# Graph attention block with residual and layer norm: an earlier second weight, a patterned warm-up, later Gram products and a row-seeded last tile

## The edit

Chunk 0 of the second weight (GRAV) is loaded right behind the first chunk of x, its products for group 0 are issued ahead of chunk 1 of the first projection, into four spare banks (two of them the Gram banks), and its later chunks are waited for one by one. The first chunk of x is loaded and rounded in halves. The warm-up is 3 products of zeros that exist from the start and 15 of two alternating values, in place of 16 products of zeros that VectorE writes. The Gram products stand one or more projection blocks later in the queue. The last tile's banks are seeded from x in rows, split into high and low parts, with the identity as the stationary operand. Of the layer norm of the last two tiles, some small operations move from VectorE and GpSimd to ScalarE, and some normalisations and aggregations stand earlier.

```diff
-        SPARE = {("z", 0, GRAV, 0): aux[:, :], ("z", 0, GRAV, 1): cross_T[:, :, :].rearrange("p t n -> p (t n)")}
+        SPARE = {("z", 0, GRAV, 0): aux[:, :], ("z", 0, GRAV, 1): cross_T[:, :, :].rearrange("p t n -> p (t n)"),
+                 ("z", 0, GRAV, 2): gram_banks[:, 0, :], ("z", 0, GRAV, 3): gram_banks[:, 1, :]}
...
-            for c in range(DC):
+            for half, cols_ in enumerate(HALVES):
+                sp.dma_start(stage[XT_SLOT[0]][:, 0, cols_], xT[0, 0][:, cols_]).then_inc(first_h_loaded[half], 16)
+            load(W_SLOT[GRAV], 0, wT_grav[0])
+            for c in range(1, DC):
                 load(XT_SLOT[0], c, xT[0, c])
-                if c > 0:
-                    load(W_SLOT[LANG], c, wT_lang[c])
-            for c in range(DC):
+                load(W_SLOT[LANG], c, wT_lang[c])
+            for c in range(1, DC):
                 load(W_SLOT[GRAV], c, wT_grav[c])
...
+            def warm_up(zero, rippled):
+                zero_weights = nc.const_aps.tensor(0.0, (P, P), F32).bitcast(F32R)
+                zero_rows = nc.const_aps.tensor(0.0, (P, 2 * P), F32).bitcast(F32R)
+                for _ in range(zero):
+                    pe.matmul(gram[:, 0, :, :], zero_weights, zero_rows, start=True, stop=True)
+                pe.wait_ge(ripple_ready, 2)
+                rows_ = ripple[:, :, :].rearrange("p n s -> p (n s)")
+                for _ in range(rippled):
+                    pe.matmul(gram[:, 0, :, :], rows_[:, 0:P], rows_, start=True, stop=True)
...
+            def z_ahead(g, w):
+                for n in range(3):
+                    if n != 1:
+                        pe.wait_ge((w_hi_ready if n == 0 else w_lo_ready)[w], 1)
+                    for j in range(DC):
+                        z_products(g, w, j, 0, (n,))
...
+                    if c == 0:
+                        z_ahead(g, GRAV)
...
-                if j == 0:
-                    pe.wait_ge(w_lo_ready[w], DC)
-                    pe.wait_ge(h_lo_ready[g], DC)
...
+                for c in range(1 if (g, w) == (0, GRAV) else 0, DC):
+                    if j == 0:
+                        pe.wait_ge(w_lo_ready[w], c + 1)
+                        pe.wait_ge(h_lo_ready[g], c + 1)
+                    last = z_products(g, w, j, c)
...
-                for i in range((cols_.stop - cols_.start) // P):
-                    for n, a in enumerate((hT_hi, hT_lo)):
-                        pe.matmul(bank(name)[:, i * P:(i + 1) * P], a[g][:, first + i, tile], ident_r[:, :],
-                                  start=(i == 0 and n == 0), stop=False, skip_group_check=True)
+                for n, part in enumerate((last_rows_hi, last_rows_lo)):
+                    pe.matmul(bank(name), ident_r[:, :], part[:, cols_], start=(n == 0), stop=False,
+                              skip_group_check=True)
...
-            warm_up(16)
+            warm_up(3, 15)
             z_first()
-            z_job(0, GRAV, 0)
+            for j in range(DC):
+                z_job(0, GRAV, j)
+            z_job(1, LANG, 0)
             grams(0, LANG)
-            z_job(0, GRAV, 1)
-            z_job(0, GRAV, 2)
-            z_job(0, GRAV, 3)
-            z_job(1, LANG, 0)
+            z_job(1, LANG, 1)
             grams(0, GRAV)
-            z_job(1, LANG, 1)
+            z_job(1, LANG, 2)
             cross_transposes(0)
-            z_job(1, LANG, 2)
             z_job(1, LANG, 3)
             z_job(1, GRAV, 0)
+            z_job(1, GRAV, 1)
             grams(1, LANG)
             spread(0)
-            z_job(1, GRAV, 1)
             z_job(1, GRAV, 2)
...
+            def add_eps_to_last():
+                i = GROUPS * TILES - 1
+                act.wait_ge(consts, 10)
+                act.wait_ge(stats_ready, i + 1)
+                act.activation(stats[:, i, 0, 2:3], stats[:, i, 0, 2:3], ACT.Identity,
+                               bias=eps_mass[:, :]).then_inc(eps_added, 1)
...
             v_part(("v", 1, 3, 0))
-            normalise(0, 3)
-            v_part(("v", 1, 3, 1))
-            normalise(1, 0)
+            v_part(("v", 1, 3, 1))
             normalise(1, 1)
+            late_minus_mean()
+            add_eps_to_last()
+            late_shift()
             normalise(1, 2)
...
+            aggregate(1, 2)
             v_part(("v", 1, 3, 1))
-            aggregate(1, 2)
-            late_variance(1, 2)
             half_statistics(0)
             half_statistics(1)
-            add_eps_to_last()
             aggregate(1, 3)
```

More of the change, by code:

```diff
@@ L58, in adj_resnorm @@
         spread_ps = aux[:, :].rearrange("p (t w m) -> p t w m", w=2, m=N)
-        SPARE = {("z", 0, GRAV, 0): aux[:, :], ("z", 0, GRAV, 1): cross_T[:, :, :].rearrange("p t n -> p (t n)")}
+        gram_banks = gram[:, :, :, :].rearrange("p (b t) w n -> p b (t w n)", b=2)
+        SPARE = {("z", 0, GRAV, 0): aux[:, :], ("z", 0, GRAV, 1): cross_T[:, :, :].rearrange("p t n -> p (t n)"),
+                 ("z", 0, GRAV, 2): gram_banks[:, 0, :], ("z", 0, GRAV, 3): gram_banks[:, 1, :]}
         assert all(RING <= JOB[name] < RING + len(SPARE) for name in SPARE)
@@ L72, in adj_resnorm @@
         v_hi, v_lo = w_hi[GRAV], w_lo[GRAV]
-        zeros = sb("zeros", [P, 2 * P], F32R)
+        last_rows_hi, last_rows_lo = zT[LANG][:, 0, 0, :], zT[LANG][:, 0, 1, :]
+        ripple = sb("ripple", [P, P, 2], F32R)
         ident = sb("ident", [P, P])
@@ L87, in adj_resnorm @@
         ln_eps = sb("ln_eps", [P, 1])
+        eps_mass = sb("eps_mass", [P, 1])
         table_probe = sb("table_probe", [P, 1])
@@ L123, in adj_resnorm @@
         stage_loaded = [[sem(f"stage_loaded{i}_{c}") for c in range(DC)] for i in range(4)]
-        first_loaded = [sem(f"first_loaded{h}") for h in range(2)]
-        first_hi_ready = sem("first_hi_ready")
+        first_w_loaded = [sem(f"first_w_loaded{h}") for h in range(2)]
+        first_h_loaded = [sem(f"first_h_loaded{h}") for h in range(2)]
+        first_w_hi_ready = sem("first_w_hi_ready")
+        first_h_hi_ready = sem("first_h_hi_ready")
         rows_loaded = [sem(f"rows_loaded{g}") for g in range(GROUPS)]
@@ L132, in adj_resnorm @@
         h_lo_ready = [sem(f"h_lo_ready{g}") for g in range(GROUPS)]
-        zeros_ready = sem("zeros_ready")
+        ripple_ready = sem("ripple_ready")
+        last_rows_hi_ready = sem("last_rows_hi_ready")
+        last_rows_lo_ready = sem("last_rows_lo_ready")
         consts = sem("consts")
@@ L240, in _ @@
             sp.wait_ge(h_lo_ready[1], DC)
-            sp.dma_start(rows[1][:, 0:LAST[1], :],
-                         x_rows[1, 0:LAST[1]].rearrange("t p d -> p t d")).then_inc(rows_loaded[1], 16)
+            sp.dma_start(rows[1][:, :, :], x_rows[1].rearrange("t p d -> p t d")).then_inc(rows_loaded[1], 16)
             for g in range(GROUPS):
@@ L261, in _ @@
             pool.memset(ln_eps[:, :], EPS_LN).then_inc(consts, 1)
+            pool.memset(eps_mass[:, :], EPS_LN * D).then_inc(consts, 1)
             pool.memset(least_sum[:, :, :], EPS_DEG).then_inc(consts, 1)
@@ L264, in _ @@
             pool.memset(kT_lo[:, :, :].bitcast(F32), 0.0).then_inc(consts, 1)
-            pool.wait_ge(consts, 8)
+            pool.wait_ge(consts, 9)
             pool.affine_select(out=ident[:, :], in_=ident[:, :], compare_op=ALU.not_equal, fill=1.0,
@@ L269, in _ @@
             pool.tensor_scalar(not_eye[:, :], ident_own[:, :], -1.0, 1.0, ALU.mult, ALU.add).then_inc(consts, 1)
-            pool.wait_ge(consts, 10)
+            pool.wait_ge(consts, 11)
             pool.wait_ge(small_loaded, 64)
@@ L305, in shifts @@
                                    ALU.mult).then_inc(shift_ready, 1)
-            for i in range(LATE):
+            for i in range(LATE + 1):
                 pool.wait_ge(moments_ready, i + 1)
@@ L311, in _ @@
                 inverse_root(i, var_eps[:, i:i + 1])
[L312 to L318, removed]
+                if i < LATE:
+                    minus_means(i)
+                    shifts(i)
             pool.wait_ge(moments_ready, LATE + 2)
@@ L336, in split3, with z_products @@
                 return last
[L338 to L341, removed]
+            def warm_up(zero, rippled):
[7 more added lines that the diff above has]
+                    pe.matmul(gram[:, 0, :, :], rows_[:, 0:P], rows_, start=True, stop=True)
+            def z_products(g, w, j, c, ns=range(3)):
+                operands = ((w_hi, hT_hi), (w_hi, hT_lo), (w_lo, hT_hi))
+                for n in ns:
+                    a, b = operands[n]
+                    last = pe.matmul(bank(("z", g, w, j)), a[w][:, c, j * P:(j + 1) * P], b[g][:, c, :],
+                                     start=(c == 0 and n == 0), stop=(c == DC - 1 and n == 2))
+                return last
+            def z_ahead(g, w):
[4 more added lines that the diff above has]
+                        z_products(g, w, j, 0, (n,))
             def z_first():
@@ L346, in z_first, with product @@
```

(165 more changed lines are left out.)

11 lines of the change are left out of this document (removed).

## The computation

```python
z_l = einsum('bnd,ed->bne', h, W_lang)
z_g = einsum('bnd,ed->bne', h, W_grav)
v   = einsum('bnd,ed->bne', h, W_V)
zn  = z_l / maximum(norm(z_l), EPS)
A_l = maximum(einsum('bnd,bmd->bnm', zn, zn), 0) * not_eye
d2  = maximum(sq + sq.T - 2 * einsum('bnd,bmd->bnm', z_g, z_g), 0)   # sq = sum(z_g * z_g)
A_g = exp(-d2 / (2 * sigma * sigma)) * not_eye
K   = w_l * row_stochastic(A_l * adj) + (1 - w_l) * row_stochastic(A_g * adj)
x   = layernorm(x + einsum('bne,de->bnd', einsum('bnm,bmd->bnd', K, v), W_O))
```

## The kernel as it stood

| quantity | value |
| --- | --- |
| time, median of 3 (lowest to highest) | 111.57 us (111.33 to 111.92) |
| profiled execution, own time | 111.19 us |
| its span (core 7, the slowest; cores 106.1 to 109.7) | 109.7 us |
| TensorE busy | 100.8 us, 92% of the span |
| VectorE busy | 69.3 us, 63% |
| ScalarE busy | 45.1 us, 41% |
| GpSimd busy | 17.4 us, 16% |
| granted TensorE clock, lowest and highest core | 0.967 (core 5), 0.998 (core 4) |
| HBM read, written | 8.16 MB, 2.10 MB |

### Profiler output for the unedited kernel

The page is one execution under the profiler, slowest core; times in us unless marked ns, Lnnn a source line. Parts: engine busy times, 40 slices in busy tenths (PEclk is TensorE's granted clock), DMA queues, the critical chain, the costliest instruction groups (busy, mean ns, idle before and its releaser), DMA issues.

```text
span 109.7 us, 1710 instructions; the slowest of 8 cores (106.1 to 109.7 us)
## 1 busy us (share of the span) xinstructions
PE 100.8 (92%) x483; PEld 85.0 (78%) x483; DVE 69.3 (63%) x150; ACT 45.1 (41%) x87; POOL 17.4 (16%) x55
## 2 busy tenths in 40 slices
PE   4948999999999999999999999999999999999910
PEld 4816788889888888889888898888888888888900
DVE  0019994497497643897627933594736888576870
ACT  2223281668766532222272322722226034529660
POOL 6000020000020000028000000009000004337550
PEclk9999999999999999999999999999999999999995
DMA  0899999997470000000000000000000000021655
GB/s 11 151 313 314 239 314 276 334 352 244 143 274 25 0 0 0 6 0 0 0 0 0 0 0 0 6 0 3 0 0 0 0 0 0 6 99 56 231 191 191
DMA packets 6280, 10.36 MB, mean 94 GB/s; under 512 B 1024, under 2 KB 1536, under 8 KB 6272
## 3 DMA queue, kind: packets, MB, share of 16 engines
q1 hardware_dynamic: 5840, 9.87, 29.5%
q10 hardware_dynamic: 432, 0.39, 1.2%
HBM read 8.16 MB, written 2.10 MB: 94 GB/s over the span
## 4 chain that ended last, share of the span: by engine, by line
PE 86%; DMA 6%; DVE 2%; issue 1%; POOLq 1%; ACTq 0%; ACT 0%; DVEq 0%
PE ring L335 35%; PE ring L400 20%; PE ring L358 10%; PE gram L443 7%; DMA stage<-wT_lang 6%; PE ring L431 4%; PE cross_T L335 3%; PE aux L335 2%; PE ring L365 2%; PE aux L464 1%; PE aux L473 1%; PE cross_T L454 1%; POOLq L43 1%; DVE stage L845 0%; DVE stats L806 0%
## 5 line engine op out<-in xcount | busy, mean ns | idle before, releaser
L335 PE MATMUL ring<-hT_hi,w_hi 128*128 128x512 f32 x40 | 15.6, 391 | 0.0
L335 PE MATMUL ring<-hT_lo,w_hi 128*128 128x512 f32 x40 | 15.6, 389 | 0.0
L335 PE MATMUL ring<-hT_hi,w_lo 128*128 128x512 f32 x40 | 15.6, 389 | 0.0
L540 ACT ACTIVATE zT<-ring 128x512 fp32r<-128x512 f32 x14 | 8.4, 598 | 16.8 <-PE ring L335 13.3
L540 ACT ACTIVATE w_hi<-ring 128x512 fp32r<-128x512 f32 (+1 forms) x13 | 7.3, 564 | 19.1 <-PE ring L400 11.9
L683 DVE TENSOR_TENSOR w_lo<-ring,w_hi 128x512 fp32r<-128x512 f32 (+1 forms) x13 | 8.4, 650 | 10.5 <-ACT w_hi L540 10.4
L683 DVE TENSOR_TENSOR zT<-ring,zT 128x512 fp32r<-128x512 f32 x14 | 9.5, 689 | 8.3 <-ACT zT L540 8.2
L400 PE MATMUL ring<-w_hi,hT_hi 128*128 128x512 f32 (+1 forms) x36 | 13.2, 368 | 0.0
L400 PE MATMUL ring<-w_hi,hT_lo 128*128 128x512 f32 (+1 forms) x36 | 13.2, 367 | 0.0
L400 PE MATMUL ring<-w_lo,hT_hi 128*128 128x512 f32 (+1 forms) x36 | 13.2, 365 | 0.0
L687 DVE TENSOR_TENSOR w_lo<-stage,w_hi 128x512 fp32r<-128x512 f32 x16 | 10.5, 694 | 0.9 <-ACT w_hi L532 0.9
(11 more groups left out here) (129 smaller groups left out, 180.2 us busy)
## 6 DMA issues: line engine op xcount, KB each, us to landing
stage<-xT SPq DMA_DIRECT2D x8, 256.0 KB, 8.9
out<-stage SPq DMA_DIRECT2D x7, 256.0 KB, 2.1
stage<-wT_grav SPq DMA_DIRECT2D x4, 256.0 KB, 8.8
stage<-w_v SPq DMA_DIRECT2D x4, 256.0 KB, 6.8
stage<-wT_o SPq DMA_DIRECT2D x4, 256.0 KB, 7.2
stage<-x SPq DMA_DIRECT2D x1, 1024.0 KB, 10.5
stage<-wT_lang SPq DMA_DIRECT2D x3, 256.0 KB, 7.3
stage<-x SPq DMA_DIRECT2D x1, 768.0 KB, 6.7
```

Of the source, the lines that this page charges most:

```text
L335: last = pe.matmul(psum, a, b, start=(n == 1), stop=(n == 3 * len(pairs)))
L540: act.activation(dst, bank(name), ACT.Copy).then_inc(hi_written, 1)
```

## Measured

New time over old: 0.959, so faster.

The kernel after the change takes 106.77 us (median of 6 runs, 106.52 to 108.31), against 111.34 us for the kernel before in the same runs: a ratio of 0.959, with a 95% interval of 0.955 to 0.964.

The account below looks back on a forecast made before the run. TensorE on the slowest core was taken to bound the kernel. Gains of 0.5 (start), 1.4 (clock) and 0.5 us (tail) made 2.4 us, less 0.3 us for handovers: 111.6 - 2.1 = 109.5 us, range 107.8 to 111.2 us.

Parts of the forecast that it names:

- the start, 0.5 us: First products on core 7: smaller first transfers may bring the first weight's second half 0.5 us sooner.
- the idle time behind the warm-up stays: Start of TensorE's work: the idle time between warm-up and real products was expected to remain; no gain counted.
- the 2.8 us at 1.2 GHz: Core 7 from 8.75 us: 34 matmuls take 10.56 us, the slow clock costing 2.8 us; half, 1.4 us, counted as gain.
- the tail: Last statistics: VectorE loses an aggregation and the late variance, about 0.4 us, and a 0.14 us addition: 0.5 us gained.
- the middle: Between start and end: the Gram products move, same in number, with operands early enough; no gain or loss.
- The second weight ahead: Twelve products, 2.7 us of work, put ahead of core 5's 2.33 us wait for the second weight, taking it away.
- I expect little: Warm-up before the first real products: its pattern was expected to bring little; no size was given.
- The strongest way to a slower time: Second weight's earlier transfer and split starve a core, its clock falls: 2.5 us lost, 113 us; slower overall had chance 0.07.
- new handovers between engines: Whole kernel: an estimated 0.3 us cost, taken off the summed gain of 2.4 us.

## Review

### Why the gain was twice the forecast

**The main cause.** The kernel is bound by TensorE from its first real product to the last 6 us, so it gains what the start gains. On the slowest core TensorE was through the first projection at 22.03 us before and at 20.30 us after, with 2.72 us of work on the second weight already done: 4.45 us of the 4.5 us between the profiled spans. The greater part comes from one edit, the first chunk of x in two transfers of 128 KB in place of one of 256 KB. Put alone into the kernel before, with the rounding and the first products in halves too, it gave 108.05 us against 111.2 us (ratio 0.976, 0.968 to 0.983). With only the transfer made whole again in the changed kernel, 110.44 us were left (ratio 0.991, 0.987 to 0.995), less than a quarter of the gain. With the two transfers the second half of the first weight is rounded from 5.3 us in the mean of the cores, without them from 7.1 to 7.4 us. The real products then follow the warm-up, which ends near 5.3 us, within 0.8 us. That is where the second gain lies: before, six of the eight cores, which were kept waiting for these operands, ran their next products at the 1.2 GHz level, 1.91 to 2.01 us for four, and on the slowest core this cost 2.8 us.

**The right direction and bound.** The forecast of a faster kernel, bound by TensorE, with the gain at the start, was right.

**The step that failed: the start, 0.5 us, and "the idle time behind the warm-up stays".** Between the slowest core before and the slowest after, TensorE's steady work begins at 5.96 us in place of 8.75 us. Two products, 0.45 us of work, had been done by then before, so this is worth 2.3 us, where 0.5 us was counted. The weight's second half came 2.1 us sooner in the mean, and 3.3 us on core 7 (8.31 to 5.03 us). The idle time did not stay. On core 7 it had been 1.5 us and 0.71 us with two slow products between; after the change there is none. Why two transfers of half the size land so much sooner was not measured. By 1.9 us SyncE had issued loads of 512 KB before and 256 KB after. At the 151 GB/s that the profile before shows from 2.7 to 5.5 us the difference is an estimated 1.7 us, at the 313 GB/s of the next 2.7 us an estimated 0.8 us: a great part of the 2.1 us may be the bytes alone. The Trainium skill, "DMA: Bandwidth & Descriptors", section "Queues, rings and completion order", says that each DMA engine takes turns between the queues packet by packet; by that rule smaller packets on one queue leave more to the other, which carries the weight. The profile agrees so far as the packets under 2 KB rise from 1,536 to 1,808; no run here shows the turns.

**The term that was too small: the 2.8 us at 1.2 GHz, of which half, 1.4 us, was counted.** On the slowest core 34 products took 2.8 us more than at full pace before; after the change the first 60 take 0.7 us more (14.34 us against 60 times 0.227 us). So 2.1 us came back. It hung on the late operands: with the halves alone in the kernel before, no core took more than 1.17 us for the first four products of the low part of x. The Trainium skill, "TensorE: Matmul & The Clock Gate", section "What's actually happening", has it that throttled is the default state and "activity releases the throttle". The traces agree on core 7, where four products took 1.91 us behind the idle stretches and 1.07 us later in unbroken work. But idle time did not always cost pace: before the change core 3 idled 1.59 us in the first products and took 1.17 us for the next four. The forecast treated the sooner operands and the clock as two gains; they are one cause. With the tail's 0.4 us and the 0.4 us lost in the middle (both below) the two make up the 4.5 us.

**The second weight ahead: right to be counted, at the wrong wait.** It was credited with taking away a wait of 2.33 us for the second weight, which only core 5 had. With the sooner start, TensorE would instead wait up to 1.67 us for the second chunk of the first projection, and the twelve products fill that. Without them the changed kernel took 108.17 us (ratio 0.974, 0.968 to 0.980), 1.6 us by the ratios (0.974 - 0.959 = 0.015).

**The pattern of the warm-up: "I expect little" was wrong in kind.** Alone on the kernel before it gave nothing (ratio 1.003, 0.999 to 1.007). With zeros in its place the changed kernel took 119.21 us (ratio 1.072, 1.067 to 1.077), because the granted clock fell to 0.81 between 10 and 12 us on four cores and stayed there to the end. The pattern earns no time, but without it the change would have been a loss of 7%.

**The strongest way to a slower time** was a core starved of operands by the earlier transfer of the second weight. It did not come about; the one that lay in wait was the 0.81 clock. Its price, 2.5 us against the tail's 0.5 us, makes 113.6 us from 111.6 us, where 113 us was written.

**The middle: nothing was forecast, 0.4 us was lost** (81.33 against 80.96 us from the end of the first projection to the last value product, with the products ahead counted in). The 0.3 us that the forecast took off for new handovers between engines is about as much.

**The tail: 0.5 us was forecast, and almost nothing of it reached the last aggregation.** It stands 2.27 us behind the last value product, 2.31 us before. VectorE's operations are gone, and the first statistics start 0.97 us behind that product (99.88 - 98.91), 1.36 us before (104.35 - 102.99). But the second statistics then wait for the last output product, which waits for the low part of the last value tile, and that chain was not shortened. The span from the end of the value products to the last instruction is 0.4 us shorter all the same (6.3 against 6.7 us), behind the aggregation. The tail was not run by itself.

### What to carry to other kernels

Where the first matmuls wait for inputs, try smaller first transfers on the other queues too, and look at the idle time between warm-up and work on every core: it costs its own length and, here on six of eight cores, then a stretch at half pace. Fill the wait that the sooner start will open behind it with products whose operands are small and early. Where such work follows a warm-up of zeros without a break, try non-zero data in the warm-up, and look at the granted clock of the whole run, of every core and of several executions, and not only of its start. Don't judge the parts of such a change one by one, since one of them can be worth nothing alone and 11% in company.

### What the runs showed of the hardware

- A third level of the granted clock, 0.81, which costs 15% of each product (0.262 us apart in place of 0.227 us). It came on 8 and on 4 cores of the profiled executions of the two kernels with a warm-up of zeros and at most 0.25 us without work on the cores that fell, before or within the first 5 us of real products, 5 to 10 us after these began. It held to the end of TensorE's work. All eight executions of these two kernels had it, on four to eight cores.
- It took cores in pairs: cores 0, 1, 6 and 7 were at 0.82 to 0.83 in the mean while 2 to 5 were at 0.99 or more in the same execution. The Trainium skill, "TensorE: Matmul & The Clock Gate", section "Seeing it yourself", describes a peak-current limiter of 13/16 (0.81) for a whole die once three of its cores run dense matmuls, and advises to budget for it in all-core kernels. The level agrees, and so does it that data decides; but the Trainium skill names all-zero operands as data that do not trip it, and here zeros went with it, ahead of real data. That it takes the whole die does not agree: two cores of each die kept the full clock. Nor did dense work on all eight cores suffice, since the changed kernel kept 0.984 or more on every core.
- Neither zeros nor unbroken work is a condition for it. On the same chip, 3 of 13 executions of the kernel before, whose profiled execution has idle time behind its warm-up of zeros, took 121.7 to 122.2 us with one pair of cores at 0.83 to 0.84, and 1 of 10 of the changed kernel with the first chunk of x whole, which has the non-zero warm-up, took 123.48 us with one pair at 0.82 to 0.83. No trace of these four was kept. So zeros followed at once by real data made the fall certain here, and the other kernels made it rare or did not show it.
- That a step from zeros to real data brings the fall, and that a longer gap or non-zero data ahead makes it rarer, fits these runs, but what the chip reacts to was not shown. With the halves alone, zeros and a gap of 0.5 to 1.8 us on every core kept 0.98 or more, but that was on another chip, on which none of 27 executions of three kernels fell. Whether any non-zero data would do, or only alternating values, was not tried.
- Halving one 256 KB transfer brought another queue's 128 KB 2.1 us sooner in the mean of the cores.
